# Loads issued inside the norms' stages, norms in four parts, and a double-buffered router bias

**Profile.** One profiled execution on the slowest core, in us unless ns is written; L12 is line 12 of the kernel. 1 busy time (PEld: TensorE's weight loads), 2 busy tenths in 40 slices (PEclk: granted clock), 3 DMA queues, 4 the chain that ended last, 5 costly groups with the idle time before them and its releaser, 6 DMA issues. The chain is left out here.

```text
span 2067.2 us, 36846 instructions
## 1 busy us (share of the span) xinstructions
PE 1621.6 (78%) x10831; PEld 1056.7 (51%) x10929; DVE 1061.9 (51%) x3457; ACT 864.9 (42%) x1269; POOL 322.6 (16%) x552
## 2 busy tenths in 40 slices
PE   1429999998899997168999999997366999732697
PEld 1214444444444443156777777775354888631355
DVE  5436767676666664233444444343554656437233
ACT  2315555555555554203444444443343444320222
POOL 1022111111111111102001001000340000010535
PEclk9669999999999999558999999999567999956989
DMA  2224433433334320301110110110001111150232
GB/s 79 70 53 62 58 51 52 62 57 53 45 62 60 55 45 2 97 0 42 47 46 36 50 47 31 51 46 16 1 0 42 47 39 43 55 207 8 76 97 72
DMA packets 79797, 106.57 MB, mean 52 GB/s; under 512 B 12040, under 2 KB 61370, under 8 KB 77558
## 3 DMA queue, kind: packets, MB, share of 16 engines
q1 hardware_dynamic: 65526, 86.35, 19.6%
q10 hardware_dynamic: 11008, 11.54, 1.6%
q0 software_dynamic: 3072, 6.44, 0.9%
HBM read 71.39 MB, written 33.95 MB: 51 GB/s over the span
## 5 line engine op out<-in xcount | busy, mean ns | idle before, releaser
L940 DVE CUSTOM_DVE_ANT_0 masked<-ps_s,mask_bf 128x512 bf16<-128x512 f32 x512 | 344.9, 690 | 146.1 <-PE ps_s L617 90.6
L1454 DVE SCALAR_TENSOR_TENSOR x_sb<-e_ps_y,weight,x_sb 128x128 f32 x512 | 144.2, 344 | 282.8 <-PE e_ps_y L1272 282.8
L1272 PEld LDWEIGHTS e_ps_y<-w,e_hid 128*128 128x128 f32 x2048 | 248.2, 192 | 57.5 <-issue 34.5
L1272 PE MATMUL e_ps_y<-w,e_hid 128*128 128x128 f32 x2048 | 249.3, 275 | 0.0
L1372 ACT ACTIVATE e_hid<-e_ps_h,b 128x512 f32<-128x512 f32 x256 | 173.8, 687 | 166.2 <-PE e_ps_h L1259 159.7
L617 PE MATMUL ps_s<-k_st,q_st 128*128 128x512 bf16 x416 | 160.1, 385 | 88.0 <-issue 45.8
L1259 PE MATMUL e_ps_h<-xlnT,w 128*128 x448 | 210.8, 593 | 0.0
L641 PE MATMUL ps_p<-q_st,k_st 128*128 128x256 bf16 x1048 | 200.5, 273 | 0.0
L829 ACT ACTIVATE probsT<-ps_p 128x1024 f32<-128x1024 f32 x130 | 133.1, 1024 | 95.9 <-PE ps_p L641 95.1
L829 ACT ACTIVATE xln<-ps_p 128x1024 f32<-128x1024 f32 x132 | 135.1, 1024 | 81.9 <-PE ps_p L641 81.1
L641 PEld LDWEIGHTS ps_p<-q_st,k_st 128*128 128x128 bf16 x1048 | 102.8, 98 | 84.7 <-issue 0.7
(11 more groups left out here) (334 smaller groups left out, 2640.0 us busy)
## 6 DMA issues: line engine op xcount, KB each, us to landing
k_st<-k_parts SPq DMA_DIRECT2D x128, 128.0 KB
sorted_x<-e_empty SPq DMA_DIRECT2D x16, 528.0 KB
xln<-sorted_x SPq DMA_DIRECT2D x24, 264.0 KB, 2.9
k_parts<-key_parts SPq DMA_DIRECT2D x16, 384.0 KB, 2.6
q_st<-q_parts SPq DMA_DIRECT2D x32, 192.0 KB
ctx_sb<-in_ctx SPq DMA_DIRECT2D x17, 256.0 KB
e_rows<-in_ctx SPq DMA_DIRECT2D x16, 256.0 KB, 3.1
v_scratch<-e_v_out ACTq DMA_DIRECT2D x16, 256.0 KB, 2.0
```

Of the source, the lines that this page charges most:

```text
L940: dve.tensor_tensor_reduce(masked[:, j % 2, :], ps_s[j % 2][:], mask_bf[:, j // 4, wi, :], 1.0, NO_MAX, ALU.add, ALU.max, m_win[:, c:c + 1 ...
L1272: mm = pe.matmul(ps_y[e % 2][:, t, :], hid[:, e % 2, half, t * P:(t + 1) * P], w2[:, e, half, :], start=(half == 0), stop=(half == 1))
L1454: dve.scalar_tensor_tensor(x_t, ps_y[e % 2][:, t, :], w_t, x_t, ALU.mult, ALU.add).then_inc(y_added, 1)
```

**Old kernel.**

| what | us |
|---|---|
| median of three runs | 2069.53 |
| profiled execution, its time | 2069.03 |
| its span | 2067.2 |
| busy: TensorE matmul, VectorE, ScalarE, GpSimd | 1621.6, 1061.9, 864.9, 322.6 |
| SyncE's issues ahead of norm 0 | 11.74 to 15.83 |
| norm 0, first statistic to last copy | 16.59 to 44.83 |
| SyncE's issues ahead of norm 1 | 823.85 to 850.15 |
| norm 1, first statistic to last copy | 850.91 to 875.36 |
| router, first turning to last addition to x | 904.32 to 934.72 |
| norm 2 (no turning), first statistic to last scaling | 1444.59 to 1463.06 |
| SyncE's issues ahead of norm 3 | 1801.86 to 1821.04 |
| norm 3, first statistic to last copy | 1822.02 to 1846.91 |

**Task.**

```python
x = x + attention0(ctx, ctx, norm(x), mask)        # 16 heads, 1601 keys
x = x + experts0(norm(x))                          # softmax router, best 4 of 16 experts
x = x + attention1(ctx, norm(x), mask_b)           # 2 heads
x = x + experts1(norm(x))                          # shared expert + best 1 of 32

def norm(x):                                       # eps = 1e-5
    return (x - mean(x)) / sqrt(var(x) + eps)

def experts0(h):
    probs = softmax(h @ router_w + router_b)
    topw, topi = top_k(probs, 4)
    c = one_hot_sum(topi, topw / sum(topw))        # tokens x 16
    return sum_e((gelu(h @ w1[e] + b1[e]) @ w2[e] + b2[e]) * c[:, e])
```

**Modification.** The loads' issues move into the SyncE stream of load_tokens (norm 0's loads) and of layer_norm (norms 1 and 3). The norm works in four parts of eight tiles with loops written out; of four tiles VectorE scales one and ScalarE three, and ScalarE's copies of a part follow the scaling of the next part. In the router wT, ps_w and ps_b get two buffers, and TensorE turns group g before it multiplies group g - 1. The diff, cut to its core:

```diff
             sp.dma_start(x_sb[:], x.rearrange("b (t p) e -> p (b t) e", p=P)).then_inc(loaded, 16)
+            for arrived, pairs in loads:
+                for load_to, load_from in pairs:
+                    sp.dma_start(load_to, load_from).then_inc(arrived, 16)
             sp.wait_ge(loaded, 16)
...
-def layer_norm(nc, tag, src, dst, tiles, transposed=None, ident=None):
-
-    STEP = 8
-    PARTS = 2
+def layer_norm(nc, tag, src, dst, tiles, transposed=None, ident=None, loads=()):
+
+
+    PARTS = 4
...
+        of = lambda p: slice(part * p, part * (p + 1))
+        groups = lambda p: range(part // 4 * p, part // 4 * (p + 1))
+
+        @block.sync
+        def _(sp):
+            for loaded, pairs in loads:
+                for load_to, load_from in pairs:
+                    sp.dma_start(load_to, load_from).then_inc(loaded, 16)
 
         @block.vector
         def _(dve):
-            for p in range(PARTS):
-                with dve.Fori(0, part // STEP) as g:
-                    for t in (g * STEP + i + p * part for i in range(STEP)):
-                        dve.bn_stats(stats[:, bass.ds(t, 1), :].rearrange("p o s -> p (o s)"),
-                                     src[:, bass.ds(t, 1), :].rearrange("p o e -> p (o e)")).then_inc(counted, 1)
-                dve.wait_ge(counted, part * (p + 1))
-
-                for t in range(part * p, part * (p + 1)):
-                    dve.bn_aggr(mv[:, t, :], stats[:, t, :]).then_inc(merged, 1)
-                dve.wait_ge(merged, part * (p + 1))
-                of = slice(part * p, part * (p + 1))
-                dve.tensor_scalar(var[:, of], mv[:, of, 1], EPS, None, ALU.add).then_inc(var_ready, 1)
-            for p in range(PARTS):
-                of = slice(part * p, part * (p + 1))
-                dve.wait_ge(root_ready, p + 1)
-                dve.scalar_tensor_tensor(shift[:, of], mv[:, of, 0], -1.0, rstd[:, of], ALU.mult,
-                                         ALU.mult).then_inc(scaled, 1)
-                dve.wait_ge(scaled, p + 1)
-
-                with dve.Fori(0, part // STEP) as g:
-                    for t in (g * STEP + i + p * part for i in range(0, STEP, 2)):
-                        dve.tensor_scalar(dst[:, bass.ds(t, 1), :].rearrange("p o e -> p (o e)"),
-                                          src[:, bass.ds(t, 1), :].rearrange("p o e -> p (o e)"),
-                                          rstd[:, bass.ds(t, 1)], shift[:, bass.ds(t, 1)],
-                                          ALU.mult, ALU.add).then_inc(normed, 1)
-            dve.wait_ge(normed, tiles // 2)
+            for p in range(PARTS + 1):
+                if p < PARTS:
+                    for t in range(part * p, part * (p + 1)):
+                        dve.bn_stats(stats[:, t, :], src[:, t, :]).then_inc(counted, 1)
+                    dve.wait_ge(counted, part * (p + 1))
+                    for t in range(part * p, part * (p + 1)):
+                        dve.bn_aggr(mv[:, t, :], stats[:, t, :]).then_inc(merged, 1)
+                    dve.wait_ge(merged, part * (p + 1))
+                    dve.tensor_scalar(var[:, of(p)], mv[:, of(p), 1], EPS, None, ALU.add).then_inc(var_ready, 1)
+                if p:
+                    dve.wait_ge(root_ready, p)
+                    dve.scalar_tensor_tensor(shift[:, of(p - 1)], mv[:, of(p - 1), 0], -1.0, rstd[:, of(p - 1)], ALU.mult,
+                                             ALU.mult).then_inc(scaled, 1)
+                    dve.wait_ge(scaled, p)
+                    for g in groups(p - 1):
+                        dve.tensor_scalar(dst[:, 4 * g, :], src[:, 4 * g, :], rstd[:, 4 * g:4 * g + 1],
+                                          shift[:, 4 * g:4 * g + 1], ALU.mult, ALU.add).then_inc(normed, 1)
+            dve.wait_ge(normed, tiles // 4)
...
+            for p in range(PARTS + 1):
+                if p < PARTS:
+                    act.wait_ge(scaled, p + 1)
+                    for g in groups(p):
+                        for t in range(4 * g + 1, 4 * g + 4):
+                            act.activation(dst[:, t, :], src[:, t, :], ACT.Identity, bias=shift[:, t:t + 1],
+                                           scale=rstd[:, t:t + 1]).then_inc(normed_act, 1)
+                if p and transposed is not None:
+                    for g in groups(p - 1):
+                        act.wait_ge(turned, g + 1)
+                        act.activation(transposed[:, g * 4 * P:(g + 1) * 4 * P],
+                                       pt[g % 2][:].rearrange("p t q -> p (t q)"), ACT.Copy).then_inc(moved, 1)
+            act.wait_ge(normed_act, tiles // 4 * 3)
+            if transposed is not None:
+                act.wait_ge(moved, tiles // 4)
...
-                    pe.wait_ge(normed, 2 * (g + 1))
-                    pe.wait_ge(normed_act, 2 * (g + 1))
+                    pe.wait_ge(normed, g + 1)
+                    pe.wait_ge(normed_act, 3 * (g + 1))
...
-        wT = a.sb("r_wT", [E0, 4, P])
+        wT = a.sb("r_wT", [E0, 2, 4, P])
         ps_l = a.ps("r_ps_l", [P, NT, E0])
-        ps_w = a.ps("r_ps_w", [P, 4, P])
-        ps_b = a.ps("r_ps_b", [P, 4, P])
+        ps_w = [a.ps(f"r_ps_w{i}", [P, 4, P]) for i in range(2)]
+        ps_b = [a.ps(f"r_ps_b{i}", [P, 4, P]) for i in range(2)]
...
-            for g in range(NT // 4):
-
-                pe.wait_ge(s_moved, g)
-                for i in range(4):
-                    mm = pe.transpose(ps_w[0:E0, i, :], weight[:, 4 * g + i, :], ident[:])
-                mm.then_inc(s_turn, 1)
-                pe.wait_ge(s_moved, g + 1)
-                pe.wait_ge(s_added, g)
-                for i in range(4):
-                    mm = pe.matmul(ps_b[:, i, :], wT[:, i, :], b2[:], start=True, stop=True)
-                mm.then_inc(s_bias, 1)
+            for g in range(NT // 4 + 1):
+                if g < NT // 4:
+                    if g >= 2:
+                        pe.wait_ge(s_moved, g - 1)
+                    for i in range(4):
+                        mm = pe.transpose(ps_w[g % 2][0:E0, i, :], weight[:, 4 * g + i, :], ident[:])
+                    mm.then_inc(s_turn, 1)
+                if g:
+                    pe.wait_ge(s_moved, g)
+                    if g >= 3:
+                        pe.wait_ge(s_added, g - 2)
+                    for i in range(4):
+                        mm = pe.matmul(ps_b[(g - 1) % 2][:, i, :], wT[:, (g - 1) % 2, i, :], b2[:], start=True, stop=True)
+                    mm.then_inc(s_bias, 1)
...
                 act.wait_ge(s_turn, g + 1)
-                act.wait_ge(s_bias, g)
-                act.activation(wT[:], ps_w[0:E0, :, :], ACT.Copy).then_inc(s_moved, 1)
+                if g >= 2:
+                    act.wait_ge(s_bias, g - 1)
+                act.activation(wT[:, g % 2, :, :], ps_w[g % 2][0:E0, :, :], ACT.Copy).then_inc(s_moved, 1)
...
-            layer_norm(nc, "ln1", x_sb, xln, NT, xlnT, ident)
-            await_loads(nc, router_loaded, n_router)
+                layer_norm(nc, "ln1", x_sb, xln, NT, xlnT, ident, [
+                    (router_loaded, router_loads), (experts_loaded, expert_loads), (small_loaded, small_loads)])
+            await_loads(nc, (router_loaded, len(router_loads)))
...
-            layer_norm(nc, "ln3", x_sb, sent[:, :, 0:E], NT, xlnT, ident)
+            wgu_loads = [(wgu[:, :, 0:I1], d["L1_ffn_routed_gate_w"].rearrange("e h i -> h e i")),
+                         (wgu[:, :, I1:], d["L1_ffn_routed_up_w"].rearrange("e h i -> h e i"))]
+            wd_loads = [(wd[:], d["L1_ffn_routed_down_w"].rearrange("e (t p) h -> p e t h", p=P))]
+            layer_norm(nc, "ln3", x_sb, sent[:, :, 0:E], NT, xlnT, ident, [(wgu_loaded, wgu_loads), (wd_loaded, wd_loads)])
```

More of the change, by code:

```diff
@@ L95, in settle, with load_tokens @@
         self.eng.wait_ge(self.sem, self.base + self.n)
-def load_tokens(nc, x, x_sb, ident, q_st, k_st):
+def load_tokens(nc, x, x_sb, ident, q_st, k_st, loads):
     with ExitStack() as st:
@@ L138, in layer_norm @@
         shift = a.sb(tag + "_shift", [P, tiles])
-        expo = a.sb(tag + "_expo", [P, tiles])
+        expo = a.sb(tag + "_expo", [P, part])
         counted, merged, var_ready, root_ready = (a.sem(tag + n) for n in ("_counted", "_merged", "_varr", "_root"))
@@ L181, in _ @@
             for p in range(PARTS):
-                of = slice(part * p, part * (p + 1))
                 pool.wait_ge(var_ready, p + 1)
-                pool.tensor_tensor(rstd[:, of], var[:, of], expo[:, of], ALU.pow).then_inc(root_ready, 1)
+                pool.tensor_tensor(rstd[:, of(p)], var[:, of(p)], expo[:], ALU.pow).then_inc(root_ready, 1)
         @block.scalar
         def _(act):
[L188 to L203, removed]
+            for p in range(PARTS + 1):
[13 more added lines that the diff above has]
+                act.wait_ge(moved, tiles // 4)
         if transposed is not None:
@@ L215, in _, with columns, rows_for_all, await_loads @@
                     mm.then_inc(turned, 1)
```

(67 more changed lines are left out.)

**Outcome.** Run time went down by 3.2%.

The changed kernel takes 2001.53 us (median of four runs, 1997.63 to 2011.43) against 2070.03 us for the kernel before in the same measurement (2068.93 to 2071.32): ratio 0.9676, 95% interval 0.964 to 0.9712, 68.5 us less. The profiled execution took 1997.63 us and has a span of 1995.9 us where it was 2067.2.

The account below looks back on a forecast made before the run. The prediction took the engine that leaves its stage last around each norm as the bound, on one core's chain of stages with barriers. Terms 25 + 22 + 9 + 1 + 9 = 66 us less gave 2004 us, range 1994 to 2015.

Parts of the forecast that it names:

- Norm 1: 25 forecast: At norm 1, issuing of some 26 us inside the norm's stage ends that stage; the router starts 25 us sooner.
- Norm 3: 22 forecast: At norm 3, 20 us of loads go and the norm itself, about 22 us in the new form, loses 2: 22 us.
- Norm 0: 9 forecast: At norm 0, 4.5 us gained from the loads and 4 to 5 from the shorter body: 9 us.
- Norm 2: 1 forecast: At norm 2, which has no loads, a gain of 1 us.
- Router: 9 forecast: In the router, double buffers remove TensorE's 0.68 us wait per group: 5 us, or 13 if the clock rises; 9 taken.
- The low-clock part: In the router, TensorE running without a gap saves 5 us over eight groups if the clock stays low.
- The way to no gain that it named: x arrives late behind the mask's bytes and stages behind the norms wait for loads: about 2070 us; within 0.2% given 0.02.

**Why the prediction was right, and which terms were off.**

The prediction was 2004 us (1994 to 2015), 66 us less; measured were 2001.53 us, 68.5 us less. The main cause is the one it named: VectorE and the engines behind it stood idle while SyncE issued loads in blocks of their own, and that time was on the path. With the loads' move alone the kernel took 2021.34 us against 2067.06, 45.7 of the 68.5 us. The norms are counted in their order: 0 ahead of attention 0, 1 ahead of the experts of layer 0, 2 ahead of attention 1, 3 ahead of the experts of layer 1.

- **Norm 1: 25 forecast, 24.6 measured.** The step said that the stage would last as long as the longer of issuing and norming, and that this is the issuing. It did: SyncE's last issue ended at 839.54, ScalarE's last copy at 833.22, and the router began at 841.11. With seventeen small loads issued in the router's block, the distance from first statistic to router fell from 28.23 to 22.03 us. Much of the issuing is one load of 16 KB, the experts' bias b1: it held SyncE's queue for 9.50 us, while the two loads in front of it, with 4 MB in all, took 2.43 (first two rows). Why b1 takes so long is not shown. The Trainium skill (DMA: Bandwidth & Descriptors, "Rules for kernel authors") says that a load whose last dimension isn't contiguous becomes one descriptor for each element; b1 is read by feature, and its 9.50 us would fit that. But the DMA engines were at work throughout those 9.50 us (share 1.07, 328 GB/s), b1 standing right behind the 4 MB, and at norm 3 a load of 4 MB right behind another held the queue for 8.11 us (last row). No run separates the two. What stood in front did count: the load of 0.5 KB right behind b1 held the queue for 4.38 us, and the same load 0.35 us when it was issued in the router's block.

```profile
814.19 2.43 SPq L157 DMA_DIRECT2D w<-in_L_ffn_w  x2
816.67 9.50 SPq L157 DMA_DIRECT2D b<-in_L_ffn_b  x1
...
1755.11 8.11 SPq L157 DMA_DIRECT2D wgu<-in_L_ffn_routed_up_w  x1
```

- **Norm 3: 22 forecast, 24.6 measured.** The loads' part was right (20 forecast, 19.5 with the loads alone). The term that was mis-sized is the norm's body: 2 forecast, 4.5 with the body alone. ScalarE's first scaling starts 5.06 us behind the first statistic and not 11.54, and first statistic to last copy fell from 24.89 to 20.36 us, where the forecast had 22. Its 24 scalings at 0.39 and 8 copies at 0.60 us make 14.2 and leave 7.8 for the first quarter's statistics; these took 5.06, and scalings and copies 15.3.
- **Norm 0: 9 forecast, 12.35 measured.** Loads 4.5, as said (4.8 alone). The body gave 8 and not 4 to 5, for the most part because the step left out ScalarE's table loads (ACT_TABLE_LOAD in the rows below). Before, two of 1.28 us stood in the way of the scaling, at 28.77 and 31.73: ScalarE's scaling took 8.97 us there (28.77 to 37.74) and 6.26 at norm 1, 2.7 of the 3.3 us that were missing. In the new body, alone as with the loads moved, a single one runs beside the first statistics (12.04); with the loads' move alone both stayed. The rest is not broken down. The Trainium skill (ScalarE: Activation LUTs, "What ACT_TABLE_LOAD costs") gives some 1283 ns for each load; the trace's 1.28 agrees. The table loads of the kernel before, then that of the changed kernel:

```profile
28.77 1.28 ACT L192 ACT_TABLE_LOAD   x1 [28.64 <-DVE ln_shift L165]
...
31.73 1.28 ACT L192 ACT_TABLE_LOAD   x1
```

```profile
12.04 1.28 ACT L195 ACT_TABLE_LOAD   x1 [11.90 <-PEq L53]
```

- **Norm 2: 1 forecast, 2.4 measured**, the same mis-sized body.
- **Router: 9 forecast, 6.4 measured.** The 9 was the middle between 5 at the low clock and 13 if the clock rose once the gaps were gone. That it might rise, as it had in norm 1's transposes, failed: TensorE was busy 23.30 of 24.05 us, and the granted clock stayed at 0.50. The low-clock part was right, with a group of 3.70 us down to 2.96, and the double-buffered bias alone gave 7.0 us (2060.09 against 2067.06).
- **Not foreseen: 1.9 given back behind norm 3.** Before, the turnings came in one burst at the end of the norm, and the clock had risen when layer 1's routing product began (0.99 over its first 2.15 us); now they come in pairs of groups with waits between, and the product runs wholly at the low clock, at 0.50 (windows in the last section).
- **The way to no gain that it named** (x late behind the mask's bytes, norms slowed or later stages waiting for loads) didn't happen. With the loads alone statistics took 294 ns as before and scalings 480 for 479, and norm 0 started at 12.07 where SyncE, before, had been free to issue from 11.74. Nor did later stages lose it again: the lead grew from 41.54 us behind the router to 43.37 at norm 2, and from 69.81 behind the routing product to 71.3 at the end.

So the sum came out 2.5 us short because body terms too small by 7.3 us (3.3, 1.4 and 2.6 at norms 0, 2 and 3) stood against a router term too large by 2.6, 0.4 at norm 1 and the 1.9 given back. That the total came so close is luck in part, as these errors cancelled. The spans of the two profiled executions lie 71.3 us apart, some 3 more than that; these are differences of 0.4 to 1.8 us in stages whose work the change leaves alone, and their cause is not shown.

**What to carry to other kernels.**

A block that only issues loads makes every other engine wait for the issuing, so put the issues into the stream of an engine that is free while others work, and then compare that stream's length with the work beside it: the longer one ends the stage. Before the parts' gains are added, look for stages where one hides the other; here 3.6 of the 4.05 us that the norm's new body gains by itself were hidden behind 26.7 us of issuing. A gap closed on TensorE is worth the gap; count a higher clock only where the granted clock is seen to rise for matmuls of that shape.

**What was not expected of the hardware.**

TensorE's granted clock stayed at its lower level (0.50, 1.2 GHz) through 24 us of nearly gapless work in the router's bias (23.30 of 24.05 us busy, 16 x 128 operands in the products), and in the changed kernel through 13.79 us of the router's back-to-back products with 16 columns:

```profile
841.11:854.90 13.79, 13.79 (x64) 13.70 (x64) 0.00 (x0) 0.00 (x0) 0.00 (x0) 0.50 0.00 1
```

The columns are the window and its length, busy us (and instructions) of TensorE's matmuls, its weight loads, VectorE, ScalarE and GpSimd, the granted clock (1.00 is 2.4 GHz), the DMA share and GB/s. In norm 3 the same 32 turnings stand ahead of the same product, mostly in one burst before and spread over the norm after. Windows of the kernel before (norm 3, then the routing product), and then of the changed kernel:

```profile
1822.00:1847.80 25.80, 7.62 (x32) 5.94 (x32) 15.28 (x84) 10.94 (x24) 5.80 (x2) 0.52 0.59 216
1847.85:1859.75 11.90, 11.90 (x64) 11.78 (x64) 0.00 (x0) 1.24 (x1) 0.96 (x6) 0.59 0.00 1
```

```profile
1754.76:1776.00 21.24, 8.00 (x32) 6.14 (x32) 12.33 (x80) 13.52 (x32) 6.58 (x5) 0.50 1.01 352
1776.12:1789.90 13.78, 13.78 (x64) 13.70 (x64) 0.00 (x0) 1.24 (x1) 0.94 (x6) 0.50 1.01 368
```

The mean granted clock of the product fell from 0.59 to 0.50 and its duration rose from 11.90 to 13.78 us. The 0.59 is a mean of two levels: before, the product began at the upper one and fell to the lower after about 20 of its 64 matmuls, while TensorE was busy without a gap.

```profile
1847.85:1850.00 2.15, 2.15 (x20) 2.15 (x20) 0.00 (x0) 1.24 (x1) 0.96 (x6) 0.99 0.01 4
1850.00:1859.75 9.75, 9.75 (x47) 9.62 (x46) 0.00 (x0) 0.00 (x0) 0.00 (x0) 0.50 0.00 0
```

The windows of the same product with the new body alone, and then with the loads' move alone:

```profile
1827.20:1841.00 13.80, 13.80 (x64) 13.70 (x64) 0.00 (x0) 1.24 (x1) 0.94 (x6) 0.50 0.00 0
```

```profile
1799.11:1812.10 12.99, 12.99 (x64) 12.86 (x64) 0.00 (x0) 1.25 (x1) 0.95 (x6) 0.54 0.65 239
```

The new body alone gives 13.80 us at 0.50 with no DMA beside the product, so the norm's new body is enough by itself to cost the 1.9 us. The loads' move alone costs 1.1 (12.99 us at 0.54), with the old body, so the clock is not lost to the body alone; the two do not add up. That the spread of the turnings is what does it in the new body fits these rows, but no run changed the spread by itself.

DMA was busy throughout the changed kernel's two windows (share 1.01, 352 and 368 GB/s) without VectorE's or ScalarE's instructions taking longer: in norm 1 with the new body alone, where next to nothing was landing (share 0.02), the same instructions took 12.33 and 13.52 us as well.

```profile
842.66:864.27 21.61, 8.00 (x32) 6.14 (x32) 12.33 (x80) 13.52 (x32) 6.63 (x5) 0.50 0.02 7
```
